# Layer-norm statistics per unit in the encoders, roots by a power on GpSimd, joint phases ahead of the others

### What is the reference?

```
def _layernorm(x, axis=-1, eps=1e-5):
    m = jnp.mean(x, axis=axis, keepdims=True)
    v = jnp.var(x, axis=axis, keepdims=True)
    return (x - m) / jnp.sqrt(v + eps)

key_phasor = jnp.exp(1j * (jnp.tanh(_mlp2(x, ke_w1, ke_b1, ke_w2, ke_b2)) * PI))
query_phasor = jnp.exp(1j * (jnp.tanh(_mlp2(x, qe_w1, qe_b1, qe_w2, qe_b2)) * PI))
kp = key_phasor.reshape(B_, L_, N_SETS, PLANES_PER_SET)
qp = query_phasor.reshape(B_, L_, N_SETS, PLANES_PER_SET)
joint_key = jnp.prod(kp, axis=2)
joint_query = jnp.prod(qp, axis=2)
km = jnp.cumsum(joint_key, axis=1)
key_memory = jnp.concatenate([jnp.zeros_like(km[:, :1]), km[:, :-1]], axis=1)
resonance_mag = jnp.abs(key_memory * jnp.conj(joint_query)).mean(-1, keepdims=True)
positions = jnp.maximum(jnp.arange(L_, dtype=x.dtype), 1.0)
norm_res = resonance_mag / jnp.sqrt(positions)[None, :, None]
```

### What was edited?

The statistics leave the tokenizer; in the encoders VectorE takes them two units ahead, aggregates them, and GpSimd makes the reciprocal roots with an addition and a power. The block `normaliser` is gone. In the tokenizer the sum of the probabilities moves between the lane shuffle and the operation that reads its result, and the low parts of the encoder weights are made piece by piece in GpSimd's last tokenizer steps. The joint angles are computed per unit in the encoders. In the phasors cosine and sine of the joint columns come first, those of the other columns behind them; the running sums lose a subtraction and a pass for the class token, and GpSimd clears `kq`.

```
@@ tokenizer, vector @@
                         nc.vector.stream_shuffle(rope_s[:, m], ps_z[m], [lane ^ 1 for lane in range(32)]).then_inc(z_moved, 1)
+                    if live(s, SCORE):
+                        p = s - SCORE
+                        dve.wait_ge(exp_done, p + 1)
+                        nc.vector.tensor_reduce(ssum[:, :], probs[:, (i - SCORE) % 2], AX_X, ALU.add).then_inc(sum_done, 1)
+                    if live(s, 0):
+                        m = i % 2
                         dve.wait_ge(z_moved, s + 1)
                         nc.vector.scalar_tensor_tensor(out=windows(rope_s[:, m]), ...).then_inc(rope_done, 1)
                     if live(s, SCORE):
-                        p, m = s - SCORE, i - SCORE
-                        dve.wait_ge(exp_done, p + 1)
-                        nc.vector.tensor_reduce(ssum[:, :], probs[:, m % 2], AX_X, ALU.add).then_inc(sum_done, 1)
+                        p = s - SCORE
                         dve.wait_ge(sum_done, p + 1)
                         after(dve, p_ready, p)
                         nc.vector.reciprocal(sinv[:, :], ssum[:, :]).then_inc(inv_done, 1)
-                    if live(s, STAT):
-                        dve.wait_ge(h_shifted, s - STAT + 1)
-                        t = s - STAT
-                        nc.vector.bn_stats(raw[:, bass.ds(t * 6, 6)], h[:, bass.ds(t * DIM, DIM)])
@@ tokenizer, gpsimd, end of a step @@
+                    elif isinstance(s, int) and s < LAST + 3 * KC:
+                        low_encoder(s - LAST)
+                def low_encoder(piece):
+                    i, k = (0, piece // 2) if piece < 2 * KC else (1, piece - 2 * KC)
+                    half = NHID * P // 2
+                    cols = slice(piece % 2 * half, (piece % 2 + 1) * half) if i == 0 else slice(0, DIM)
+                    pool.wait_ge(enc_high, i + 1)
+                    nc.gpsimd.tensor_tensor(enc_hl[i][:, LO, k, cols], enc_w[i][:, k, cols], high(enc_hl[i][:, HI, k, cols]), ALU.subtract)
                 steps(pool, step)
-                for i in range(len(enc_w)):
-                    pool.wait_ge(enc_high, i + 1)
-                    nc.gpsimd.tensor_tensor(enc_hl[i][:, LO], enc_w[i][:, :, :], high(enc_hl[i][:, HI]), ALU.subtract)
@@ encoders, vector @@
+                def statistics(u, m):
+                    for i in range(tiles(u)):
+                        n = nc.vector.bn_stats(ln_raw[:, m, i, :], h[:, bass.ds((u * EU + i) * DIM, DIM)])
+                    n.then_inc(raw_done, 1)
+                def aggregate(u, m):
+                    for i in range(tiles(u)):
+                        n = nc.vector.bn_aggr(ln_agg[:, m, i, :], ln_raw[:, m, i, :])
+                    n.then_inc(agg_ready, 1)
+                def normalise(u, m):
+                    dve.wait_ge(rstd_ready, u + 1)
                     after(dve, xt_ready, u)
...
+                def joint_phases(u):
+                    m = tiles(u)
+                    q = th[:, bass.ds(u * EU * NCOL, m * NCOL)].rearrange("p (i n) -> p i n", n=NCOL)[:, :, 0:COL_L].rearrange("p i (q n) -> p i q n", q=2)
+                    sets = q[:, :, :, JOINT:JOINT + PLANES].rearrange("p i q (s j) -> p i q j s", s=SETS)
+                    dve.wait_ge(ph_copied, u + 1)
+                    nc.vector.tensor_reduce(jsum[:, 0:m], sets, AX_X, ALU.add).then_inc(joint_summed, 1)
+                    dve.wait_ge(joint_summed, u + 1)
+                    nc.vector.tensor_scalar(jturn[:, 0:m], jsum[:, 0:m], 0.5, MAGIC, ALU.mult, ALU.add).then_inc(joint_turned, 1)
+                    dve.wait_ge(joint_turned, u + 1)
+                    nc.vector.tensor_scalar(jturn[:, 0:m], jturn[:, 0:m], MAGIC, -2.0, ALU.subtract, ALU.mult).then_inc(joint_back, 1)
+                    dve.wait_ge(joint_back, u + 1)
+                    nc.vector.tensor_tensor(q[:, :, :, 0:JOINT], jturn[:, 0:m], jsum[:, 0:m], ALU.add)
                 def unit(u, m):
                     if first(u):
-                        normalise(u)
+                        for v in range(2):
+                            statistics(v, v)
+                            dve.wait_ge(raw_done, v + 1)
+                            aggregate(v, v)
+                        normalise(u, m)
...
+                    ahead = not isinstance(u, int) or u + 2 <= UNITS
+                    if ahead:
+                        statistics(u + 2, m)
+                        dve.wait_ge(raw_done, u + 3)
+                    if not first(u):
+                        joint_phases(u - 1)
+                    if ahead:
+                        aggregate(u + 2, m)
@@ encoders, gpsimd @@
+                def deviation(u, m):
+                    w = tiles(u)
+                    var = ln_agg[:, m, 0:w, 1]
+                    pool.wait_ge(agg_ready, u + 1)
+                    nc.gpsimd.tensor_tensor(var, var, g["eps"][:, 0:1].to_broadcast([P, w]), ALU.add).then_inc(eps_added, 1)
+                    pool.wait_ge(eps_added, u + 1)
+                    nc.gpsimd.tensor_tensor(ln_rstd[:, m, 0:w], var, g["minus_half"][:, 0:w], ALU.pow).then_inc(rstd_ready, 1)
@@ phasors, vector @@
-                for q, c in enumerate((COL_K, COL_Q)):
-                    V.tensor_tensor(part[0][:, :, q, :], sets(c, 0), sets(c, 1), ALU.add)
-                    V.tensor_tensor(part[1][:, :, q, :], sets(c, 2), sets(c, 3), ALU.add)
...
-                V.scalar_tensor_tensor(out=trig[:, :, 0, :], in0=t3[:, :, 0:NPH], scalar=-1.0, in1=t3[:, :, 0:NPH],
-                                       op0=ALU.mult, op1=ALU.max).then_inc(abs_done, 1)
-                V.memset(g["kq"][:, :, :, :], 0.0)
+                for c in (COL_K, COL_Q):
+                    n = magnitude(cosine[:, :, c:c + JOINT], angle[:, :, c:c + JOINT])
+                n.then_inc(abs_done, 1)
...
+                for out, x in zip(others(cosine), others(angle)):
+                    magnitude(out, x).then_inc(abs_done, 1)
+                dve.wait_ge(trig_ready, 2)
                 dve.wait_ge(sums_ready, 1)
+                done(V.tensor_tensor(first, first, g["jcls"][:, :].unsqueeze(1).to_broadcast([P, B, 2 * JOINT]), ALU.add))
...
-                done(V.tensor_tensor(tot[:, :], tot[:, :], ps_tot[:, :], ALU.subtract))
+                dve.wait_ge(sums_ready, 2)
                 done(V.tensor_tensor(km[:, :], tot[:, :], ps_pre[:, :], ALU.add))
@@ phasors, scalar @@
-                act.wait_ge(joint_ready, 1)
-                nc.scalar.activation(trig[:, :, 1, :], t3[:, :, 0:NPH], ACT.Sin, scale=PI_IN)
+                nc.scalar.activation(joint(sine), joint(angle), ACT.Sin, scale=PI_IN)
                 act.wait_ge(abs_done, 1)
-                nc.scalar.activation(trig[:, :, 0, :], trig[:, :, 0, :], ACT.Sin, bias=g["half_pi"][:, :], scale=-PI).then_inc(trig_ready, 1)
+                nc.scalar.activation(joint(cosine), joint(cosine), ACT.Sin, bias=g["half_pi"][:, :], scale=-PI).then_inc(trig_ready, 1)
...
+                for out, x in zip(others(sine), others(angle)):
+                    nc.scalar.activation(out, x, ACT.Sin, scale=PI_IN)
+                for i, x in enumerate(others(cosine)):
+                    act.wait_ge(abs_done, i + 2)
+                    nc.scalar.activation(x, x, ACT.Sin, bias=g["half_pi"][:, :], scale=-PI)
@@ phasors, tensor: ps_tot for all first, then ps_pre @@
-                pe.wait_ge(trig_ready, 2)
+                pe.wait_ge(trig_ready, 1)
```

More of the change, by code:

```diff
@@ L36 @@
 C_TRI = C_SIN + WTOK
-C_STRICT = C_TRI + P
-C_ONES = C_STRICT + P
+C_REST = C_TRI + P
+C_ONES = C_REST + P
 C_POS = C_ONES + P
@@ L118, in tokenizer @@
         p_ready, pt_copied, out_copied = sem("p_ready"), sem("pt_copied"), sem("out_copied")
-        h_copied, h_shifted = sem("h_copied"), sem("h_shifted")
+        h_copied = sem("h_copied")
         ps_z, ps_vh, ps_pt = g["bank"][0:2], g["bank"][2], g["bank"][3]
@@ L127, in tokenizer @@
         wide, wqkv, scal, sc = g["wide"], g["wqkv"], g["scal"], g["sc"]
-        const, h, raw = g["const"], g["h"], g["raw"]
+        const, h = g["const"], g["h"]
         ident = const[:, C_ID:C_ID + P]
@@ L133, in tokenizer @@
         SPLIT = 5
-        SCORE, NORM, PT, AV, PROJ, SHIFT, STAT = 5, 6, 7, 8, 12, 13, 14
+        SCORE, NORM, PT, AV, PROJ, SHIFT = 5, 6, 7, 8, 12, 13
         WIDE, SCALARS = 2, 12
@@ L147, in steps @@
                     step(r * TURN + i, i)
-            for s in range(LAST - TURN, LAST + STAT):
+            for s in range(LAST - TURN, LAST + SHIFT):
                 step(s, s % TURN)
@@ L346, in weights @@
                     V.memset(g["half_pi"][:, :], float(np.float32(np.pi / 2)))
+                    V.memset(g["minus_half"][:, :], -0.5)
                     V.memset(g["eps"][:, :], EPS)
@@ L374, in _ @@
                 dve.wait_ge(cls_loaded, 16)
-                nc.vector.bn_stats(raw[:, CLS * 6:NT * 6], h[:, CLS * DIM:NT * DIM])
             @block.gpsimd
@@ L395, in step @@
                         tile = h[:, bass.ds(t * DIM, DIM)]
```

(100 more changed lines are left out.)

### What does the profiler show before the change?

One profiled execution on the slowest core, in us unless ns is written; L12 is line 12 of the kernel. 1 busy time (PEld: TensorE's weight loads), 2 busy tenths in 40 slices (PEclk: granted clock), 3 DMA queues, 4 the chain that ended last, 5 costly groups with the idle time before them and its releaser, 6 DMA issues. The chain is left out here.

```text
span 1162.7 us, 30182 instructions
## 1 busy us (share of the span) xinstructions
PE 1005.4 (86%) x10631; PEld 867.6 (75%) x10631; DVE 733.9 (63%) x1916; ACT 617.0 (53%) x1505; POOL 435.1 (37%) x765
## 2 busy tenths in 40 slices
PE   6899999999849999999998299999993119999996
PEld 5677777777639999999997167778772118999995
DVE  6999999999733332222222558888888755556442
ACT  5666666666534545545544434444545606666552
POOL 4777777777551111111110033333550022432321
PEclk9999999999889999999999579999996558999998
DMA  6111001000000000000000001113113510111100
GB/s 194 34 30 29 27 27 30 29 27 7 2 1 1 2 0 0 0 0 0 0 0 1 9 9 47 36 37 128 36 38 133 191 36 28 52 49 37 45 28 18
DMA packets 44071, 40.66 MB, mean 35 GB/s; under 512 B 4932, under 2 KB 41320, under 8 KB 44008
## 3 DMA queue, kind: packets, MB, share of 16 engines
q1 hardware_dynamic: 40936, 31.44, 8.4%
q0 software_dynamic: 3072, 8.39, 2.3%
HBM read 18.84 MB, written 20.98 MB: 34 GB/s over the span
## 5 line engine op out<-in xcount | busy, mean ns | idle before, releaser
L628 DVE TENSOR_TENSOR xn_t<-bank,xn_t 128x512 fp32r<-128x512 f32 (+1 forms) x33 | 22.6, 684 | 197.5 <-ACT xn_t L673 197.5
L687 ACT ACTIVATE hid<-bank,enc_b 128x256 f32<-128x256 f32 (+1 forms) x231 | 109.2, 473 | 58.8 <-PE bank L80 58.8
L78 PE MATMUL bank<-xn_t,enc_w 128*128 128x256 f32 (+1 forms) x462 | 133.0, 288 | 1.5 <-DVE xn_t L628 1.5
L664 POOL TENSOR_TENSOR h<-h,bias_wide 128x512 f32 (+2 forms) x33 | 42.1, 1276 | 235.9 <-DVE xn L621 235.9
L80 PE MATMUL bank<-xn_t,enc_w 128*128 128x256 f32 (+1 forms) x462 | 129.2, 280 | 0.0
L79 PE MATMUL bank<-xn_t,enc_w 128*128 128x256 f32 (+1 forms) x462 | 129.2, 280 | 0.0
L403 POOL TENSOR_TENSOR V<-V 128x512 f32<-128x512 f32 x64 | 82.6, 1291 | 70.9 <-DVE V L318 70.9
L78 PEld LDWEIGHTS bank<-xn_t,enc_w 128*128 128x128 f32 x462 | 87.7, 190 | 7.4 <-issue 5.5
L429 ACT ACTIVATE V<-V 128x512 f32<-128x512 f32 x64 | 40.4, 631 | 89.8 <-DVE V L307 89.8
L80 PEld LDWEIGHTS bank<-xn_t,enc_w 128*128 128x128 f32 x462 | 87.8, 190 | 0.0
L79 PEld LDWEIGHTS bank<-xn_t,enc_w 128*128 128x128 f32 x462 | 87.7, 190 | 0.0
(11 more groups left out here) (330 smaller groups left out, 3143.8 us busy)
## 6 DMA issues: line engine op xcount, KB each, us to landing
V<-in_x_t SPq DMA_DIRECT2D x64, 128.0 KB, 2.2
rows<-h SPq DMA_DIRECT2D x16, 512.0 KB
out<-h SPq DMA_DIRECT2D x16, 512.0 KB
ffn_raw<-in_ffn_w SPq DMA_DIRECT2D x2, 1024.0 KB, 7.3
th<-in_enc_w SPq DMA_DIRECT2D x1, 896.0 KB, 6.2
V<-in_qkv_w SPq DMA_DIRECT2D x3, 256.0 KB, 3.7
f_h<-rows,idx POOLq DMA_INDIRECT x32, 2.8
out<-f_res,idx POOLq DMA_INDIRECT x32, 2.4
```

The costliest lines, as they stand in the source:

```text
L78: nc.tensor.matmul(out, lhs[HI], rhs[HI], start=start, stop=False)
L664: nc.gpsimd.tensor_tensor(rest, rest, wide[:, W_OUT, :].unsqueeze(1).to_broadcast([P, w, DIM]), ALU.add)
L687: nc.scalar.activation(hid[:, c, 0:n], ring[c % RING][:, 0:n], ACT.Gelu, bias=b1[:, c:c + 1]).then_inc(gelu_done, 1)
```

### What were the times without the change?

| | before |
|---|---|
| median of 3 runs | 1164.72 us (1164.63 to 1168.06) |
| profiled execution, its own time | 1164.46 us |
| its span in the trace | 1162.7 us |
| TensorE busy | 1005.4 us (86%) |
| VectorE busy | 733.9 us (63%) |
| ScalarE busy | 617.0 us (53%) |
| GpSimd busy | 435.1 us (37%) |
| mean granted TensorE clock | 0.934 |

### What happened to the run time?

New time over old: 0.9736, so faster.

| | before | after |
|---|---|---|
| median | 1165.56 us (4 runs, 1164.63 to 1168.06) | 1135.22 us (4 runs, 1132.77 to 1137.48) |
| span of the profiled execution | 1162.7 us | 1133.5 us |
| VectorE busy | 733.9 us | 782.8 us |
| GpSimd busy | 435.1 us | 472.9 us |

The ratio is 0.9736, with a 95% interval from 0.971 to 0.9762: 30.3 us less by the medians, 29.2 us by the two spans. The 1.2 us at the end are no gain of the change: the code behind the gate is the same, and over the six traces of this case it takes between 499.86 and 501.87 us.

A forecast was written before the change was run, and what follows sets the result against it. The prediction took VectorE and TensorE as both nearly full in the tokenizer, with TensorE capping the gain there, and the phasors' path as serial. Its terms 6 + 5.4 + 1 + 11 gave 23 us less: 1142 us, range 1132 to 1152.

The forecast's parts named there:

- The tokenizer's term: Tokenizer: taking the row statistics off VectorE and moving the sum of the probabilities gains 6 us.
- That cap: Tokenizer: TensorE, idle only 3.31 of 98 us, limits VectorE's gain to about 10 us over some 290 us of steady steps.
- The phasors: Phasors, serial path: joint sums done ahead and the split absolute value and sines save about 11 us; running sums start near 641.3.
- Between tokenizer and encoders: Tokenizer to first encoder operation: low parts move into idle time, normaliser goes, about 2.8 us comes; 5.4 of 8.2 us gained.
- One more microsecond: Start of the encoders: 1 us more gained because TensorE idles less ahead of its first product.
- The encoders: Encoders: about 2.3 us per unit of moved work on VectorE is hidden in its idle time of 6 us each.
- The strongest counter-case: GpSimd's power takes some 4 us, each normalisation is 2 us late, 31 times, ending near 1204 us; slower had chance 0.05.

### Why the prediction held in its direction, and where its sum was off

The kernel went from 1165.56 to 1135.22 us, inside the forecast range of 1132 to 1152, but 7 us below the likeliest value of 1142. The main cause of the gain is that VectorE no longer sets the tokenizer's step: the step fell from 4.72 to 4.42 us, the time of TensorE's own work, which is 13.2 us over the stage. By the two traces the gain of 29.2 us is made of 13.2 us in the tokenizer, 11.25 us in the phasors, 5.6 us between tokenizer and encoders and 1.2 us in the rest, where the code is unchanged, less 2.1 us that the encoders lost.

**The tokenizer's term was mis-sized: 6 us counted, 13.2 measured.** The prediction saw that VectorE was nearly full and got time back, and then capped the gain by TensorE's idle time, 3.31 us of a stretch of 98, at about 10 us in all. That cap was the step that failed. The mean step, from one of VectorE's maximum operations to the next over the 14th to the 60th, shrank from 4.72 to 4.42 us, which is 6.3%, where the idle time allowed 3.4%. TensorE had waited more than its records show. In the trace before, the last four matmuls of a step are recorded as 1.02 us, and the next group starts 1.30 us after their start, of which only 0.28 appear as idle:

```profile
157.69 1.02 PE L283 MATMUL bank<-V 128*128 128x256 f32 x4
158.99 0.63 PE L236 MATMUL bank<-const,V 128*128 128x128 f32 x4 [0.28 <-issue]
```

After the change the same four are recorded with the same 1.02 us, but the next group starts 0.86 us after their start, so the recorded duration (the profile models the ends of matmuls) held 0.16 us in which TensorE could have begun something else:

```profile
153.58 1.02 PE L283 MATMUL bank<-V 128*128 128x256 f32 x4
154.44 0.60 PE L236 MATMUL bank<-const,V 128*128 128x128 f32 x4
```

Start to start, the wait was 0.44 us at this place. This place is one of the longer ones: over the groups recorded whole from 100 to 198 us the median distance was 1.14 us before, a wait of 0.28, and 0.86 after. The busy time of weight loads was the better sign: 73.66 of 98 us before, 81.48 after, at the same work per step. The Trainium skill, Perfetto Trace Analysis, section "Identifying the Most-Contended Engine", says that matmul busy time is a poor measure because matmuls are pipelined, and points to the busy time of weight loads. On the choice of measure this trace agrees (94.69 and 98.00 us of matmuls against 73.66 and 81.48 of weight loads). The reason that this section of the Trainium skill gives, that pipelined instructions look smaller in the trace, does not show here: the four matmuls are recorded 0.16 us longer than the distance to the next group.

**Why VectorE's step fell under TensorE's.** Two edits act there, and each alone is enough: the row statistics left VectorE, and the sum of the probabilities moved to between the lane shuffle and the operation that reads its result. With the statistics put back on VectorE and only the new order kept, the step was 4.42 us; with the old order put back and only the statistics gone, it was 4.44 us; in the kernel before it was 4.72. TensorE was full in both trials (98.00 and 97.97 of 98 us), and the distance between its two groups had the same median of 0.86 us in both as with the whole change, so TensorE sets the step once either edit is made, and the second edit buys nothing more here. No run has both put back in the changed kernel. But the low parts of the encoder weights start only at 291.4 us, behind the 60th maximum, and with the shifted tiles back in their places the step was still 4.42 us, so these two other edits do not make the gain.

Each of the two edits took 0.45 us off the stretch from the lane shuffle to the next maximum (median 2.73 to 2.28 us), more than the 0.30 us by which the step could fall; the new order did so with the same operations in it. That its gain is the wait of an operation for the one right ahead of it, and the later issue of what stands behind such a wait, is read from the starts and was not measured by itself. The prediction named both edits but did not see that either would do.

**The phasors came out as counted**: 11 us forecast, 11.25 measured, and the running sums start 6.37 us after the last move of phases where 6.7 were counted. With cosine and sine of all columns in one pass again, the way to the gate grew by 5.13 us, from 15.75 to 20.88; so the split gives a little under half of the 11.25. The remaining 6.1 us lie, by the starts in the traces before and with one pass, in three places: TensorE's first sum comes 3.4 us sooner after the last move of phases, mostly as the joint sums are taken ahead; the running sums start 2.41 us after it where they started 3.87 us after it, as TensorE makes the totals first and the other sums behind them; and from there to the gate 10.60 us became 9.32, with the subtraction and the class token's pass gone. No run takes these three apart. With the change VectorE works on the absolute values of the other columns (3.47 us, until 623.97) ahead of the operation that takes TensorE's totals. That operation starts 2.14 us after TensorE's first sum, against 2.19 where VectorE sat idle for it, so the other columns cost the way nothing here.

**Between tokenizer and encoders** 5.4 us were counted and 5.6 measured (8.18 to 2.56). One more microsecond was counted for TensorE idling less ahead of its first product, and it did not come: from the first normalisation to VectorE's second `xn_t` operation it took 11.56 us before and 11.51 after. TensorE did idle less ahead of that product, 4.57 us against 10.09. But the granted clock was low there as before, 0.59 from 324 to 330 us against 0.50 from 343 to 349.

**The encoders were forecast to hide the added work**, and they did: VectorE's busy time rose by 2.44 us a unit, and TensorE stayed full (220 of the 220 us from 365 to 585). Yet they lost 2.1 us. With a constant tile of 128 bytes per partition laid elsewhere, so that all tiles behind it were back in their old places, the encoders took 291.26 us in one execution with all the added work in them, against 293.46, and the pace of the units was that of the kernel before. The loss is one of placement, not of work.

**The strongest counter-case**, a power of 4 us on GpSimd that would have ended near 1204 us, did not happen: the power for a unit of two columns took 0.70 us in the median. VectorE did wait for these roots, 30.8 us in 28 units, but TensorE had other work in the meantime.

### What carries over to other kernels?

Measure the reserve of a TensorE stage from start to start of its groups, not from its idle time: recorded matmul durations overlap, and here hid 0.16 us of a typical wait of 0.28. Where two edits relieve the same engine, ask which engine sets the step after the first, since the second may add nothing. In a chain of dependent steps over all columns, let the columns that the next stage needs go first and move per-unit sums into an earlier stage with idle time.

### What did the runs show of the hardware that was not expected?

The time of a GpSimd power grows with its columns: 0.70 us for two, 5.43 us for 32. The long one, in the one place where it ran beside VectorE's normalisations, did them no harm, while an ordinary addition on GpSimd did: VectorE's pair of normalisations takes 0.72 us while the power of 5.43 us runs, and 1.71 us while GpSimd adds over 512 columns. The timeline after the change:

```profile
325.36 5.43 POOL L687 TENSOR_TENSOR rpos<-posn,minus_half 128x32 f32<-128x32 f32 x1
...
327.67 0.72 DVE L607 TENSOR_SCALAR xn<-h,e_agg,e_rstd 128x256 f32<-128x256 f32 x2
...
436.81 1.30 POOL L691 TENSOR_TENSOR h<-h,bias_wide 128x512 f32 x1
436.88 1.71 DVE L607 TENSOR_SCALAR xn<-h,e_agg,e_rstd 128x256 f32 x2 [1.10 <-POOL e_rstd L679]
```

The Trainium skill, SBUF — State Buffer, section "Who interferes with whom", says that a VectorE operation in a two-port mode, which `tensor_scalar` can enter, and a GpSimd operation exclude each other for a whole instruction. The addition agrees with it (1.71 us against 0.72); under the running power no such hold shows, and there the measurement decides. The delay is hidden in this kernel: in the unit whose normalisation starts at 419.36 it ends at 421.06, and TensorE turns those rows at 422.24.

A shift of all later tiles by 128 bytes per partition changed TensorE's pace in the encoders: 8.75 us for every unit, against 8.61 and 8.76 in turn. Which operand causes it stays open.
